# Two instruction orders for a pipelined attention and FFN layer on five engines

## The edit

The single loop over `n` on each engine becomes two functions, `first_part` for part 0 and `second_part` for part 1, with orders of their own. In part 0 `gate`, `linear`, `narrow` and `add` of the FFN move from step n-2 to n-3. GpSimd's sums (`add`) are issued one half at a time, the roots' first three operations on VectorE become three calls, and the order in which ScalarE squares the halves of q and k is set per part. The arithmetic is the same. The diff, cut to its core:

```diff
-        FIRST = {"k_squared": 1}
+        FIRST = [{"q_squared": 1, "k_squared": 1},
+                 {}]
 # GpSimd
-                def add(rotated, a, c, t2, done):
-                    for h in range(2):
-                        pool.wait_ge(*at(rotated, a, h))
-                    for e in range(2):
-                        dst = halves(c[:])[:, :, 1 - e, :]
-                        ins = pool.tensor_tensor(dst, dst, halves(t2[:])[:, :, e, :], ALU.add)
-                    ins.then_inc(s[done], 1)
+                def add(rotated, a, c, t2, e, done):
+                    if e == 0:
+                        for h in range(2):
+                            pool.wait_ge(*at(rotated, a, h))
+                    dst = halves(c[:])[:, :, 1 - e, :]
+                    ins = pool.tensor_tensor(dst, dst, halves(t2[:])[:, :, e, :], ALU.add)
...
-        add_q(n + 1); refine(sums(plan, n + 1, n - 2), n + 1 + 1); add_k(n + 1)
+    def first_part(n):
+        add_q(n + 1, 1); add_k(n + 1, 0); add_k(n + 1, 1)
+        refine(sums(plan, n + 1, n - 2), n + 1 + 1); add_q(n + 2, 0)
+    def second_part(n):
+        add_k(n + 1, 0); add_k(n + 1, 1); add_q(n + 2, 0); add_q(n + 2, 1)
+        refine(sums(plan, n + 2, n - 1), n + 2 + 1)
 # TensorE
-        project_q(n + 1, 1); project_k(n + 1, 0); project_k(n + 1, 1)
-        scores(n, 0); scores(n, 1); output(n - 1); project_v(n + 1, 0)
-        turn_p(n, 0); project_v(n + 1, 1); values(n, 0); turn_xn(n - 2)
-        turn_p(n, 1); gate(n - 2); turn_o(n, 0); linear(n - 2); turn_k(n + 1, 0)
-        values(n, 1); narrow(n - 2); turn_k(n + 1, 1); turn_q(n + 1, 0)
-        project_q(n + 2, 0); turn_o(n, 1); turn_xf(n - 1); turn_q(n + 1, 1)
+    def first_part(n):
+        gate(n - 3); turn_p(n, 0); output(n - 1); project_v(n + 1, 0); linear(n - 3)
+        values(n, 0); turn_p(n, 1); project_v(n + 1, 1); narrow(n - 3); values(n, 1)
+        turn_xf(n - 1); turn_o(n, 0); turn_k(n + 1, 0); turn_k(n + 1, 1)
+        project_q(n + 2, 0); turn_o(n, 1); turn_q(n + 1, 0); turn_q(n + 1, 1)
+        project_q(n + 2, 1); scores(n + 1, 0); scores(n + 1, 1)
+        project_k(n + 2, 0); turn_xn(n - 2); project_k(n + 2, 1)
+    def second_part(n):
+        turn_o(n, 1); narrow(n - 2); project_q(n + 2, 0); turn_q(n + 1, 1)
+        project_q(n + 2, 1); turn_k(n + 1, 0); project_k(n + 2, 0); turn_k(n + 1, 1)
+        project_k(n + 2, 1); scores(n + 1, 0); scores(n + 1, 1); project_v(n + 2, 0)
+        output(n); turn_p(n + 1, 0); project_v(n + 2, 1); values(n + 1, 0)
+        turn_xn(n - 1); turn_p(n + 1, 1); gate(n - 1); values(n + 1, 1)
+        turn_o(n + 1, 0); linear(n - 1); turn_q(n + 2, 0); turn_xf(n)
 # VectorE
-        norm_q(n + 1); norm_k(n + 1); roots(sums(plan, n + 1, n - 2)); maxima(n, 0)
-        rotate_k(n + 1, 1); maxima(n, 1); roots_done(n + 1 + 1); normalize_x(n - 2)
-        add_up(n, 0); add_up(n, 1); invert(n); divide(n, 0); scale_k(n + 1)
-        output(n - 1); gated(n - 2); scale_q(n + 1); divide(n, 1); add(n - 2)
-        tables(n + 2); rotate_q(n + 2, 0); norm_x(n - 1); rotate_q(n + 2, 1); rotate_k(n + 2, 0)
+    def first_part(n):
+        output(n - 1); roots_done(n + 1 + 1); scale_k(n + 1); add(n - 3); divide(n, 1)
+        normalize_x(n - 2); scale_q(n + 1); norm_x(n - 1); tables(n + 2)
+        rotate_q(n + 2, 0); rotate_q(n + 2, 1); maxima(n + 1, 0); norm_q(n + 2)
+        rotate_k(n + 2, 0); rotate_k(n + 2, 1); norm_k(n + 2); roots_floor(...)
+        maxima(n + 1, 1); roots_shift(...); roots_guess(...); add_up(n + 1, 0)
+        add_up(n + 1, 1); gated(n - 2); invert(n + 1); divide(n + 1, 0)
+    def second_part(n):
+        add_up(n, 0); roots_done(n + 1 + 1); normalize_x(n - 2); add_up(n, 1)
+        invert(n); divide(n, 0); scale_q(n + 1); output(n - 1); divide(n, 1)
+        scale_k(n + 1); gated(n - 2); norm_x(n - 1); add(n - 2); tables(n + 2)
+        rotate_q(n + 2, 0); rotate_q(n + 2, 1); rotate_k(n + 2, 0)
+        norm_q(n + 2); norm_k(n + 2); roots_floor(...); roots_shift(...); roots_guess(...)
+        maxima(n + 1, 0); rotate_k(n + 2, 1); maxima(n + 1, 1)
 # on every engine
-                for n in range(-4, N + 6):
+                for n in range(-4, N + 6):
+                    (second_part if plan.first else first_part)(n)
```

More of the change, by code:

```diff
@@ L126, in do, with rsqrt_shift, rsqrt_guess @@
         self.after()
+def rsqrt_shift(dve, y, x):
+    return dve.tensor_scalar(y.bitcast(I32), x.bitcast(I32), 1, None, ALU.logical_shift_right)
+def rsqrt_guess(dve, y):
+    return dve.tensor_scalar(y.bitcast(I32), y.bitcast(I32), -1.0, 1596981248.0, ALU.mult, ALU.add)
 def rsqrt_start(dve, ch, y, x):
-    ch.do(dve.tensor_scalar(y.bitcast(I32), x.bitcast(I32), 1, None, ALU.logical_shift_right))
-    ch.do(dve.tensor_scalar(y.bitcast(I32), y.bitcast(I32), -1.0, 1596981248.0, ALU.mult, ALU.add))
+    ch.do(rsqrt_shift(dve, y, x))
+    ch.do(rsqrt_guess(dve, y))
 FIT, FIT_CUBE = 1.5540299, 0.5551779
@@ L1377, in l1_ffn_phase, with counting @@
         s |= {n: sem("f_" + n) for n in in_halves}
-        FIRST = {"k_squared": 1}
-        at = lambda n, a, h: (s[n], 2 * a + (1 if h == FIRST.get(n, 0) else 2))
+        FIRST = [{"q_squared": 1, "k_squared": 1},
+                 {}]
+        def counting(plan):
+            first = FIRST[PLANS.index(plan)]
+            return lambda n, a, h: (s[n], 2 * a + (1 if h == first.get(n, 0) else 2))
         v2_in = (s["v2_even"], s["v2_odd"])
@@ L1399, in follow @@
                 steps, N, real, whole, i = view(plan)
+                at = counting(plan)
                 load_attn_weights(sp, io, keep, 1)
@@ L1435, in follow, with add_q, add_k @@
                 steps, N, real, whole, i = view(plan)
+                at = counting(plan)
                 ch = Chain(pool, s["p_chain"])
-                def add(rotated, a, c, t2, done):
-                    for h in range(2):
-                        pool.wait_ge(*at(rotated, a, h))
-                    for e in range(2):
-                        dst = halves(c[:])[:, :, 1 - e, :]
-                        ins = pool.tensor_tensor(dst, dst, halves(t2[:])[:, :, e, :], ALU.add)
-                    ins.then_inc(s[done], 1)
[L1446 to L1450, removed]
+                def add(rotated, a, c, t2, e, done):
[4 more added lines that the diff above has]
+                    ins = pool.tensor_tensor(dst, dst, halves(t2[:])[:, :, e, :], ALU.add)
+                    if e == 0:
+                        ch.mark(ins)
+                    else:
+                        ins.then_inc(s[done], 1)
+                def add_q(n, e):
+                    add("q_rotated", i[n], qc, t2q, e, "q_summed")
+                def add_k(n, e):
+                    add("k_rotated", n, kc, t2k, e, "k_summed")
                 def refine(r, k):
@@ L1467, in clear_v2 @@
                 def clear_v2():
+                    ch.after()
                     pool.wait_ge(s["q_summed"], 1)
@@ L1474, in clear_v2 @@
                             pool.wait_ge(s["zeroed"], 5 + 2 * b + a)
-                for n in range(-4, N + 6):
+                def first_part(n):
                     if whole(n + 1):
-                        add_q(n + 1)
+                        add_q(n + 1, 1)
+                    if real(n + 1):
+                        add_k(n + 1, 0)
+                        add_k(n + 1, 1)
                     if real(n + 1) or whole(n - 2):
                         refine(sums(plan, n + 1, n - 2), n + 1 + 1)
-                    if real(n + 1):
-                        add_k(n + 1)
+                    if whole(n + 2):
+                        add_q(n + 2, 0)
                     if n == -1:
                         clear_v2()
+                def second_part(n):
+                    if real(n + 1):
+                        add_k(n + 1, 0)
+                        add_k(n + 1, 1)
+                    if whole(n + 2):
+                        add_q(n + 2, 0)
+                        add_q(n + 2, 1)
+                    if real(n + 2) or whole(n - 1):
+                        refine(sums(plan, n + 2, n - 1), n + 2 + 1)
+                    if n == -1:
+                        clear_v2()
+                for n in range(-4, N + 6):
+                    (second_part if plan.first else first_part)(n)
             by_plan(pool, keep, follow)
@@ L1569, in weights @@
                             load_ffn_weights(act, io, keep, l)
[L1571 to L1575, removed]
+                def first_part(n):
                     if whole(n):
+                        take_p(n, 0)
+                        exps(n, 1)
                         take_p(n, 1)
+                    if real(n + 1):
+                        take_v(n + 1, 0)
+                        take_v(n + 1, 1)
+                    if whole(n):
                         take_oT(n, 0)
                     if real(n + 1):
-                        take_v(n + 1, 1)
                         take_kT(n + 1, 0)
                         take_kT(n + 1, 1)
```

(200 more changed lines are left out.)

## The computation

```python
def attn_layer(x, Wqkv, qs, ksc, Wo):            # 16 heads of 64, INNER = 1024
    q, k, v = jnp.split(x @ Wqkv, 3, -1)         # and split into heads
    q = l2norm(q) * qs
    k = l2norm(k) * ksc
    q = q * cos * scale + rotate_half(q) * sin * scale
    k = k * cos * inv + rotate_half(k) * sin * inv
    out = local_attention(q, k, v)               # windows of 32, each sees itself and the one before
    return out @ Wo

def ffn_layer(x, g, bln, W1, b1, W2, b2):
    xn = (x - mu) / jnp.sqrt(var + 1e-05) * g + bln
    a, gate = jnp.split(xn @ W1 + b1, 2, -1)
    return a * jax.nn.gelu(gate, approximate=False) @ W2 + b2

for l in range(6):                               # residual sums
    x = x + attn_layer(x, ...)
    x = x + ffn_layer(x, ...)
```

## The kernel as it stood

| what | value |
|---|---|
| time, median of 3 runs | 1094.47 us (1093.96 to 1120.1) |
| time of the profiled execution | 1093.44 us, span 1091.6 us |
| spans of the even cores 0, 2, 4, 6 | 1091.5, 1091.0, 1091.6, 1090.6 us |
| spans of the odd cores 1, 3, 5, 7 | 1077.2, 1077.5, 1075.9, 1076.4 us |
| core 4, 600 to 720 us: busy | PE 107.60, DVE 107.82, ACT 76.11, POOL 40.20 us |
| core 5, 560 to 640 us: busy | PE 72.83, DVE 70.51, ACT 53.03, POOL 26.92 us |
| granted TensorE clock in both stretches | 1.00 of full speed |

### Its profile

One profiled execution on the slowest core, in us unless ns is written; L12 is line 12 of the kernel. 1 busy time (PEld: TensorE's weight loads), 2 busy tenths in 40 slices (PEclk: granted clock), 3 DMA queues, 4 the chain that ended last, 5 costly groups with the idle time before them and its releaser, 6 DMA issues. The chain is left out here.

```text
span 1091.6 us, 24365 instructions; the slowest of 8 cores (1075.9 to 1091.6 us)
## 1 busy us (share of the span) xinstructions
PE 888.7 (81%) x9467; PEld 581.9 (53%) x9467; DVE 873.9 (80%) x1762; ACT 622.1 (57%) x1114; POOL 364.3 (33%) x655
## 2 busy tenths in 40 slices
PE   1677778868998557989898989898988898989873
PEld 0325556636666524565556556655665566556662
DVE  7989889139888367889888988898889888988842
ACT  1646677645555015466656665666566666666641
POOL 7078800022221064432343234323432343234310
PEclk9999999979999759999999999999999999999995
DMA  6500000000000041112242224222422242221110
GB/s 157 150 1 2 2 2 3 3 3 1 1 1 1 2 126 50 40 41 66 52 116 59 66 53 116 60 64 55 117 59 64 55 117 59 62 56 40 40 40 16
DMA packets 38228, 55.05 MB, mean 50 GB/s; under 512 B 7632, under 2 KB 20430, under 8 KB 37326
## 3 DMA queue, kind: packets, MB, share of 16 engines
q1 hardware_dynamic: 31334, 42.79, 15.9%
q10 hardware_dynamic: 6760, 10.48, 3.0%
HBM read 21.45 MB, written 0.33 MB: 20 GB/s over the span
## 5 line engine op out<-in xcount | busy, mean ns | idle before, releaser
L1629 PE MATMUL PR<-Wqkv,XA 128*128 128x512 f32 x360 | 198.7, 639 | 51.1 <-DVE t2q L1822 30.3
L1443 POOL TENSOR_TENSOR qc<-qc,t2q 128x512 f32<-128x512 f32 x60 | 75.2, 1275 | 327.5 <-DVE t2q L1822 327.5
L1629 PEld LDWEIGHTS PR<-Wqkv,XA 128*128 128x128 f32 x360 | 55.5, 194 | 115.6 <-issue 101.1
L812 DVE TENSOR_REDUCE mxh<-pS 128x1 f32<-128x512 f32 x160 | 98.9, 682 | 10.2 <-PE pS L603 9.8
L506 ACT ACTIVATE PT<-pE 128x512 f32<-128x512 f32 x160 | 83.8, 606 | 20.6 <-PE pE L616 20.2
L1531 ACT ACTIVATE kT<-PS 64x512 f32<-64x512 f32 x120 | 71.0, 592 | 34.3 <-PE PS L1645 33.4
L1541 ACT ACTIVATE E<-E 128x512 f32<-128x512 f32 x60 | 37.8, 630 | 84.7 <-DVE E L1886 84.7
L1821 DVE TENSOR_TENSOR qc<-PR,t_cos_q 128x512 f32<-128x512 f32 x60 | 41.5, 692 | 47.7 <-PE PR L1629 25.6
L1501 ACT ACTIVATE sqb<-PR 128x512 f32<-128x512 f32 x60 | 32.6, 595 | 81.4 <-PE PR L1629 81.4
L1443 POOL TENSOR_TENSOR kc<-kc,t2k 128x512 f32<-128x512 f32 x60 | 75.1, 1273 | 7.4 <-POOL rr L1464 7.4
L1726 PE MATMUL PF<-xnT,W 128*128 128x128 f32 x360 | 58.5, 301 | 14.2 <-ACT G L1557 9.7
(11 more groups left out here) (282 smaller groups left out, 2210.1 us busy)
## 6 DMA issues: line engine op xcount, KB each, us to landing
V<-V SPq DMA_DIRECT2D x180, 128.0 KB, 2.4
V<-V SPq DMA_DIRECT2D x120, 64.0 KB, 2.1
Wqkv<-in_L_ffn_Wqkv ACTq DMA_DIRECT2D x4, 1536.0 KB, 6.5
Wqkv<-in_L_ffn_Wqkv SPq DMA_DIRECT2D x2, 1536.0 KB, 8.6
Wo<-in_L_ffn_Wo ACTq DMA_DIRECT2D x4, 512.0 KB, 8.9
W<-in_L_ffn_W ACTq DMA_DIRECT2D x4, 341.0 KB
Wo<-in_L_ffn_Wo SPq DMA_DIRECT2D x2, 512.0 KB, 10.1
W<-in_L_ffn_W SPq DMA_DIRECT2D x2, 341.0 KB
```

What stands on the lines that cost most here:

```text
L812: dve.tensor_reduce(mxh[:, h, a:a + 1], pS[:, j % BANKS, :], AX_X, ALU.max).then_inc(s["max_done"], 1)
L1443: ins = pool.tensor_tensor(dst, dst, halves(t2[:])[:, :, e, :], ALU.add)
L1629: pe.matmul(PR[:, h, :], tile(XA, n), Wqkv[:, l % 2, c:c + 512], start=True, stop=True)\
```

## On the chip

Change in run time: -1.8%.

| | before | after |
|---|---|---|
| ratio of times, 95% interval | 1 | 0.9817 [0.98, 0.9834] |
| time of the profiled execution | 1093.44 us | 1072.84 us |
| spans of the even cores (part 0), mean | 1091.2 us | 1047.0 us |
| spans of the odd cores (part 1), mean | 1076.8 us | 1069.5 us |

What follows compares the result with a forecast made beforehand. The part ending last sets the time; only waits can go. Part 0 saves 1.0 + 0.2 + 0.6 us less 0.4 us, about 1.4 us x 30 = 42 us, giving 1052 us; part 1 ends about 1050 us. Range 1032 to 1078 us.

Steps and rivals of the forecast that it cites:

- 1.4 us a step, 42 us in all: Part 0: about 1.4 us saved in each of 30 steps, 42 us, so 1052 us.
- VectorE's waits for q's projection: Part 0: 0.89 us, with 0.72 us for ScalarE's squares, shrinking to perhaps 0.6 us together; 1.0 us saved.
- for the roots: Part 0: the roots' operations stand between others, about 0.2 us more saved.
- a new one for the exponentials: Part 0: 0.4 us set against the gain for new waits, without naming the exponentials in that term.
- the wait for the squares: Part 0: VectorE's 0.72 us for ScalarE, to shrink with q's projection wait to perhaps 0.6 us together.
- That GpSimd would be idle at the normalisation: Both parts: GpSimd has no sums ready at the normalisation of x, 0.6 us saved a step.
- 1 us x 27 = 27 us: Part 1: 0.6 us and part of its 1.29 us wait saved, counted as 1 us for 27 steps.
- The wait behind that sum: Part 1: its 1.29 us wait was to lose a part, within the 1 us counted a step.
- 1050 us forecast for them: Part 1, odd cores: 27 us saved, so ending at about 1050 us.

## Looking back

### Why the prediction was right for part 0 and wrong for the time

Two parts of the same program run on the even and the odd cores, and the kernel's time is that of the slower part. The forecast was 1052 us, both parts ending together, with 1032 to 1078 us as its range; the time came to about 1074 us, within the range but with half the forecast gain (20 us in place of 42 us).

- **Part 0 came out as forecast, its terms only in part.** Forecast: 1.4 us a step, 42 us in all. Measured: the step fell from 21.72 to 20.00 us and the even cores from 1091.2 to 1047.0 us. By rows: VectorE's waits for q's projection (0.89 us), for the FFN product (0.31 us) and for the roots (0.21 us) are gone, that for the squares is 0.83 us in place of 0.72 us, and a new one for the exponentials is 0.39 us on average, which makes 0.9 us; the normalisation of x went from 0.95 to 0.28 us, which makes 0.7 us. So the wait for the squares rose where it was to shrink, and the wait for the FFN product, which the forecast did not count, made up for it.
- **That the total met the forecast so closely is in part luck.** The step gained 1.72 us, which over 30 steps would be 52 us and not 44 us. On core 4 the first four steps lost 2.1 us (84.1 us in place of 82.0 us; the first values product waited 3.44 us there for GpSimd's clearing of the value buffer), the next 25 gained 42.0 us, and what follows the last step's sum of k's squares gained 5.4 us.
- **That GpSimd would be idle at the normalisation was right for part 0 only.** In part 1 the operation fell from 0.94 to 0.61 us, 0.33 us of the 0.6 us forecast: it starts at 906.17 us while GpSimd's first sum for k runs (905.43 us, two halves in 2.51 us) and ends at 906.78 us, about where the first half ends. With part 1's old order put back it began 0.17 us behind the start of that sum and took 1.20 us. The Trainium skill, in "SBUF — State Buffer", section "Who interferes with whom", states that a VectorE operation in a two-port mode and a GpSimd instruction exclude each other for a whole instruction. The trace agrees, with 0.28 us alone and 0.61, 0.95 or 1.20 us by how much of a sum is left; in which mode the operation ran no run here shows.
- **The step that failed is part 1's: "1 us x 27 = 27 us".** The odd cores gained 7.3 us. Part 1 has three layers of five tiles and then three of four. In the ordinary five-tile step the gain was 0.85 us (20.87 us in place of 21.72 us), near the forecast. In the four-tile layers the forecast itself saw that the projection of q follows directly on the FFN sum that it needs, and still counted 1 us; the gain of the ordinary step there was 0.15 us. The wait behind that sum, of which a part was to go, stayed at 1.29 us. The wait for the squares rose from 0.72 to 1.22 us, which ate the 0.33 us of the normalisation and part of what the waits for the roots (0.21 us, now gone) and for the FFN product (0.32 us, now 0.16 us) gave. The twelve steps took 264.85 us in place of 265.61 us.
- **The main cause is that loop: in the four-tile layers each step pays for the way from the FFN product over the sum to the projection and its rotation.** With part 1's projections reading a fixed tile, and nothing else changed, the step fell from 21.95 to 20.87 us, the length in the five-tile layers, and the time from about 1074 to about 1063 us. With ScalarE's squares of q in the other order, which tests whether the longer wait for them is the cause instead, the steps rose by 0.17 us and the time stayed near 1075 us.
- **A loss at the start was not foreseen.** The clearing of the value buffer, 7.37 us of GpSimd, moved behind the second step's roots, and the first values product waited 7.19 us. With the clearing ahead of the first sums the time was about 1068 us. On core 5 only half of the gain lies at the start; the other half lies in two later steps, over which the granted TensorE clock averaged 0.93 and 0.76 of full speed in the changed kernel and 1.00 and 0.83 in this one. Whether the clearing brought that about stays open.
- **Some 6 us of part 1's forecast stay open.** With the projections on a fixed tile and the clearing early the time was 1058.7 us, and the odd cores ended at 1056.2 us, against 1050 us forecast for them. On core 5 the ordinary step of 20.87 us then gained 0.85 us in the five-tile and 1.24 us in the four-tile layers, but the first two steps (41.01 us in place of 40.73 us) and the one long step in each four-tile layer (22.4 to 23.2 us in place of 22.2 us) gained nothing; why was not sought.
- **With part 0's new order alone,** and part 1 back at its old one, the kernel took 1076.3 us, a ratio of 0.9823 in place of 0.9817 with both: the end had passed to the odd cores, so of part 0's 44 us only the lead over them counted.

### What to carry to other kernels

Where cores run different parts, take the gain of each part by itself and let the slower one decide: 44 us in one part were worth 20 us here. Ask of a software pipeline how many steps lie between a result and its use in the next layer. In this kernel an order that starts the use a step after the result hid the round trip (0.21 us of wait), and one that starts it in the same step paid it (1.29 us), in the old order of part 1 as in the new. Look also at what runs once at the start: the clearing, which nothing waited for in one order, stood in front of the first product in the other.

### What the runs showed that was not expected

Shortening one wait can lengthen others by as much: taking 0.6 us from the wait for q's squares brought 0.4 to 0.6 us for k's projection and 0.4 us for k's squares. And the normalisation of x, 128x128 on VectorE, took 0.28, 0.61, 0.95 or 1.20 us by when it fell on GpSimd's sums.
